# Row stages of attention and routing: VectorE one step behind TensorE, and the router spread over four steps

**Profiler page.** One profiled execution on the slowest core, in us unless ns is written; L12 is line 12 of the kernel. 1 busy time (PEld: TensorE's weight loads), 2 busy tenths in 40 slices (PEclk: granted clock), 3 DMA queues, 4 the chain that ended last, 5 costly groups with the idle time before them and its releaser, 6 DMA issues.

```text
span 228.6 us, 6912 instructions
## 1 busy us (share of the span) xinstructions
PE 198.9 (87%) x2736; PEld 98.7 (43%) x2736; DVE 163.5 (72%) x473; ACT 124.4 (54%) x277; POOL 79.3 (35%) x122
## 2 busy tenths in 40 slices
PE   7989997898889678989998899899979799997980
PEld 2453443353344335643543465344435354454430
DVE  5547969877976688897749788876678942136876
ACT  3392005465745546646668547476675567773370
POOL 7389990102212200102654110055550101616654
PEclk9999998599979999999999999999999999999997
DMA  5255542462223422100000000000000000000001
GB/s 143 56 152 127 139 131 96 129 157 58 83 97 92 118 93 96 49 3 3 16 11 17 11 3 7 3 0 19 24 13 3 3 3 4 11 16 11 0 11 46
DMA packets 16847, 11.74 MB, mean 51 GB/s; under 512 B 4432, under 2 KB 16432, under 8 KB 16816
## 3 DMA queue, kind: packets, MB, share of 16 engines
q1 hardware_dynamic: 15072, 9.58, 15.0%
q0 software_dynamic: 768, 1.57, 2.5%
q10 hardware_dynamic: 976, 0.16, 0.4%
HBM read 1.73 MB, written 1.05 MB: 12 GB/s over the span
## 4 chain that ended last, share of the span: by engine, by line
PE 49%; DVE 26%; POOL 8%; ACT 7%; issue 6%; DMA 1%; SPq 1%; ACTq 0%; DVEq 0%; POOLq 0%
PE PV L719 9%; DVE MX L1105 8%; DVE TOK L1085 5%; PE SM L652 5%; PE SA L697 4%; PE MB L794 3%; PE MB L596 3%; PE MA L794 3%; POOL RS L498 3%; PE SA L691 3%; PE SM L646 3%; DVE ST L1067 2%; PE MA L617 2%; ACT FT L951 2%; PE MB L736 2%
## 5 line engine op out<-in xcount | busy, mean ns | idle before, releaser
L1105 DVE TENSOR_REDUCE MX<-SM 128x1 f32<-128x512 f32 (+5 forms) x192 | 98.6, 552 | 25.8 <-PE SM L652 25.0
L930 ACT ACTIVATE PR<-SA 128x512 f32<-128x512 f32 x136 | 78.2, 599 | 55.8 <-PE SA L697 50.4
L652 PE MATMUL SM<-KS,QS 64*64 64x64 bf16 (+7 forms) x512 | 57.9, 292 | 0.0
L697 PE MATMUL SA<-QS,KS 64*64 64x64 bf16 (+5 forms) x504 | 47.6, 287 | 0.0
L646 PE MATMUL SM<-MSK,identb 64*64 64x64 bf16 (+1 forms) x384 | 41.7, 217 | 6.5 <-DVE MX L1105 6.2
L719 PE MATMUL PV<-PR,VB 128*32 128x256 f32 (+7 forms) x544 | 40.9, 413 | 0.0
L523 POOL TENSOR_TENSOR PROD<-PROD 128x512 f32<-128x512 f32 x12 | 15.3, 1273 | 56.0 <-ACT PROD L967 56.0
L691 PE MATMUL SA<-MSK,identb 64*64 64x128 bf16 (+2 forms) x272 | 30.3, 230 | 2.9 <-ACT PR L930 1.6
L691 PEld LDWEIGHTS SA<-MSK,identb 64*64 64x64 bf16 x272 | 13.7, 106 | 38.4 <-ACT PR L930 24.0
L498 POOL TENSOR_TENSOR RS<-VE,mhalf 128x4 f32<-128x4 f32 (+1 forms) x9 | 8.6, 950 | 54.3 <-DVE VE L1075 54.2
L646 PEld LDWEIGHTS SM<-MSK,identb 64*64 64x64 bf16 x384 | 19.4, 106 | 16.6 <-DVE MX L1105 11.7
(11 more groups left out here) (165 smaller groups left out, 254.0 us busy)
## 6 DMA issues: line engine op xcount, KB each, us to landing
QS<-PT SPq DMA_DIRECT2D x48, 64.0 KB, 2.1
KS<-PT POOLq DMA_DIRECT2D x24, 64.0 KB, 2.3
KS<-PT SPq DMA_DIRECT2D x24, 64.0 KB, 2.1
X<-in_L_attn_x_dram SPq DMA_DIRECT2D x4, 256.0 KB, 3.6
QS<-ZR SPq DMA_DIRECT2D x8, 128.0 KB, 3.1
KS<-ON SPq DMA_DIRECT2D x8, 128.0 KB, 2.9
out_dram<-TOK SPq DMA_DIRECT2D x15, 64.0 KB, 1.5
WE<-in_L_ffn_We_dram SPq DMA_DIRECT2D x1, 512.0 KB, 5.4
```

The source lines that it names most:

```text
L652: last = pe.matmul(bank[SUB * s:SUB * s + SUB, SUB * c * j:SUB * c * (j + 1)], QS[k, b, h, SUB * i:SUB * c], KS[k, b, h, 0:SUB * c], start ...
L697: last = pe.matmul(bank[SUB * s:SUB * s + SUB, at:at + SUB * n], KS[k, b, h, SUB * i:SUB * i + SUB], QS[k, b, h, SUB * q:SUB * (q + n)], s ...
L930: act.activation(PR[:, turn_of % NPR, q:q + m, 0:w], att_bank(u, t)[:, :].rearrange("p (j w) -> p j w", j=m), ACT.Exp, scale=SCALE).then_i ...
L1105: dve.tensor_reduce(MX[:, u % 2, q:q + m, c - 1], SM[F % NSM][:, 0:m * SUB * c].rearrange("p (j w) -> p j w", j=m), AX.X, ALU.max).then_in ...
```

**Starting point.**

| what | value |
|---|---|
| three runs, median | 231.26 us |
| the profiled execution, its own time | 230.39 us |
| span of the profile | 228.6 us |
| TensorE busy | 198.9 us (87%) |
| VectorE busy | 163.5 us (72%) |
| ScalarE busy | 124.4 us (54%) |
| GpSimd busy | 79.3 us (35%) |
| chain that ended last | TensorE 49%, VectorE 26%, GpSimd 8%, ScalarE 7% |

**Computes.**

```python
x = x + attn(layernorm(x))     # 16 heads of 8, causal, softmax; W_dq, W_uq, W_dkv, W_uk, W_uv, W_o
x = x + ffn(layernorm(x))

def ffn(x):                    # 8 experts, the best two of each token
    gates = softmax(x @ Wg + bg)
    topk_gates, topk_idx = top_k(gates, 2)
    topk_gates = topk_gates / sum(topk_gates)
    expert_out = einsum('nd,edo->neo', x, We) + be
    return sum(expert_out[topk_idx] * topk_gates)
```

**Patch.** Three tables are changed and nothing else. VectorE takes the two halves of the attention output, the residual and the router one step behind TensorE's step (`LATE`: oT0, oT1, y, logits from 0 to 1). TensorE's transposes and products move forward by one step (onT, y), by three (x2T, logits). With `y` at 15 and one step late, VectorE's residual and the statistics of the second layernorm stay in step 16, and the variance stays in step 17. The outputs of the second layernorm stay in steps 19 and 20. VectorE's part of the router was in steps 26 (logits, top 8, indices, gates) and 28 (their spread over the experts); it is now in 24 (logits and top 8), 25 (indices), 26 (gates) and 27 (their spread). The values of rows 2 and 3 are projected three steps earlier. The step of a transpose and the step of the next stage that reads it can be seen in the diff.

```diff
-PREP = {2: dict(ln1=33, ln1_var=35, ln1_out=37, ln1_out2=38, xT=44, q=48, k=50, stack=53, v=92),
-        3: dict(ln1=57, ln1_var=59, ln1_out=61, ln1_out2=62, xT=64, q=68, k=72, stack=75, v=140)}
-
-POST = dict(oT0=8, oT1=10, onT=14, y=16, ln2=16, ln2_var=17, ln2_out=19, ln2_out2=20, x2T=24, logits=26, index=26,
-            top=26, gates=26, gates2=28)
+PREP = {2: dict(ln1=33, ln1_var=35, ln1_out=37, ln1_out2=38, xT=44, q=48, k=50, stack=53, v=89),
+        3: dict(ln1=57, ln1_var=59, ln1_out=61, ln1_out2=62, xT=64, q=68, k=72, stack=75, v=137)}
+
+POST = dict(oT0=8, oT1=10, onT=13, y=15, ln2=15, ln2_var=16, ln2_out=19, ln2_out2=20, x2T=21, logits=23, index=24,
+            top=24, gates=26, gates2=27)
...
-LATE = dict(xT=1, q=0, k=2, q_rest=0, k_rest=2, oT0=0, oT1=0, onT=0, y=0, x2T=0, logits=0, v=2, lo=1, hi=0, hi2=1)
+LATE = dict(xT=1, q=0, k=2, q_rest=0, k_rest=2, oT0=1, oT1=1, onT=0, y=1, x2T=0, logits=1, v=2, lo=1, hi=0, hi2=1)
```

**Outcome.** Slower: a run takes 9.3% more time than it did.

| what | before | after |
|---|---|---|
| median (lowest to highest), us | 232.03 (230.92 to 234.15) | 254.02 (252.22 to 255.48) |
| ratio, 95% interval | | 1.093 (1.082 to 1.104) |
| profiled execution, its own time | 230.39 | 253.90 |
| span of the profile | 228.6 | 252.1 |
| mean granted clock of TensorE | 0.971 | 0.909 |

A forecast was written before the change was run, and what follows sets the result against it. Neither TensorE nor VectorE alone was taken as the bound in a row's stages; their waits for each other cost time. Per row 0.6 + 1.4 - 1.2 = +0.8 us, so 231.3 + 2.5 = 233.8 us, range 229.5 to 237.5.

The forecast's parts named there:

- the sum: Per row of stages: 0.6 + 1.4 - 1.2 = +0.8 us, taken as +2.5 us for three rows.
- the new wait at x2T: Step 21: TensorE's transpose of the second layernorm would wait 1.4 us for input VectorE still makes in step 20.
- The router's gain: Spreading VectorE's router work would remove its 1.03 us stall and most of 1.5 us score-bank waits; at most 1.2 us a row.
- The second transpose's wait: Step 10, attention output: first half normalised only after step 9's maximum, so TensorE's wait grows 0.5 to 0.8 us.

**Why the prediction was wrong.**

The forecast was 233.8 us and at most 237.5; the kernel took 254.0 us. The direction was right, the size was not.

**The main cause.** TensorE's stages moved ahead of VectorE's answers, and that cost twice, about as much in falls of TensorE's clock as in waits at the full clock. TensorE asks for the transpose of the second layernorm in step 21, one step behind the step in which VectorE makes its input, and stands idle for 1.8 us in each of three rows. Behind that wait its granted clock falls to 0.50, which is 1.2 GHz for 2.4, in two stretches of each row; sixteen products that took 1.07 us took 1.93 us. The proof of the clock's part is by adding work: with eight matmuls of zeros in the place of the idle time, and no wait removed, the kernel took 245.9 us for 254.0 us; with ScalarE's router exponential a step later as well it took 240.6 us, at a mean clock of 0.97 for 0.91. Cut at the first transpose of each row, the profile of this last kernel is 11.6 us shorter than the changed kernel's from row 0 to the end: that is what the fall of the clock cost. The other 11.1 us over the kernel before are lost at the full clock, in waits, that at x2T (the transpose of the second layernorm) the longest of the new ones.

**One step that failed: the sum had no term for the clock.** The forecast read the new wait at x2T right in kind and nearly in size, and counted it as 1.4 us. What it brought with it, TensorE at half speed behind it, was put at nothing; it cost 3.3 us a row in rows 0 and 1 and 5.0 us in row 2. The profile before had a hint. There too the clock was at 0.66 from 65 to 70 us, behind a microsecond in which TensorE was busy for only 0.49 us and two waits of 0.38 and 0.33 us for VectorE. The Trainium skill says in "TensorE: Matmul & The Clock Gate", "What's actually happening", that the throttled clock is the default and activity releases it. The trace of the changed kernel agrees: in all three rows the fall came behind a wait of 1.82 or 1.83 us, and the clock was back at 1.00 after further work.

**The other step: the waits themselves, 0.8 us a row forecast and 3.9 us measured.** With the clock held a row took 47.74 us for 43.81 us. This alone puts the kernel outside the forecast: 240.6 us, for 237.5 us at most. Three terms were off.

- The router's gain, 1.2 us a row, didn't come. The stalls behind VectorE's maxima were 1.4 us in row 1, for 1.5 us before, each in three pieces. The Trainium skill says in "Perfetto Trace Analysis", "Optimizing Scalar/DVE Operations", that where VectorE isn't saturated but makes other engines idle, breaking up its instructions may let work complete sooner. Here the longest piece fell from 1.0 to 0.6 us, and the row was no shorter. Its stages stand in the steps with the longest maxima; that this is the reason isn't shown. With ScalarE's router exponential in its old step these stalls were 0.8 us, but TensorE then stood 1.4 us for ScalarE, and the row took the same 47.75 us.
- The wait at x2T was 1.82 us where 1.4 us was forecast. The values' product, which stood just ahead of x2T, had been moved three steps forward. With only the router and x2T moved and that product left in place, the wait was 1.36 and 1.37 us, just as forecast, in the two rows that have the product, and 1.83 us in the one that has none.
- The second transpose's wait grew by 0.9 us (0.47 to 1.36 us), where I had 0.6 us.

The rest, 1.2 us a row, had no term and stands mostly around the router; which wait sets it stays open. A slip besides: three rows of 0.8 us are 2.4 us and not 2.5.

**A wait not seen.** ScalarE's router exponential kept its place in step 24 while the VectorE result that it reads moved to the end of that step; in row 1 ScalarE waited 1.25 us for that result, the attention exponentials stood behind, and TensorE stood 1.43 us for them. Moved a step later by itself, it gave back 3.1 us (250.9 us), none of it in rows 0 and 1 of the profile. It isn't the cause of the second halved stretch, which stayed.

**What the two parts did.** The late router with x2T three steps forward, alone, took 242.3 us; the late normalising with the projection a step and the values three steps forward, alone, 239.3 us; together 254.0 us. In the rows whose clock held, the first cost 2.36 us and the second 1.55 us, and together they cost 3.9 us: in these rows the parts simply add. What is over and above comes with the clock, which held in some rows of either part alone and fell in every row of both together. Undoing the late normalising within the whole change gained 0.1 us in row 0 and 1.7 us in row 1 of the profile, but only 0.7 us in the median (253.4 us): x2T's wait stayed at 1.82 us, and the clock fell behind it. The mean clock was lower there (0.894 for 0.909); half of that difference stands ahead of every changed stage, and its cause stays open.

**What to carry to other kernels.**

Before a stage of an in-order engine is moved forward, compare in the trace the end of its input with the time at which the engine would get to its new place; a stage asked for one step behind its producer waits for all of the lag between the engines. Here the fall of the clock doubled the loss, 11.6 us on top of 11.1 us at the full clock: look in the trace at the granted clock behind similar gaps, and if a wait must stay, work that nobody needs may be cheaper than idling (24 matmuls of zeros saved 8 us). To price a fall of the clock, compare the length of a stage with that of a kernel that keeps the clock: span times (1 - clock) gave 5.1 us a row, the comparison 3.3 us. When VectorE is told to take a result later, move every other reader of its answer as well, on ScalarE too.

**What the runs showed of the hardware that I had not expected.**

- The granted clock fell behind idle times of 1.82 us, in row after row of the changed kernel, and behind one of 1.37 us but not behind one of 1.36 us in the same place of another row. The same kernel then differs by several microseconds from one execution to the next: with zeros ahead of x2T it took between 242.2 us (clock 0.975) and 247.3 us (0.941).
- One fall came with a second one. In the changed kernel the clock was back at 0.93 for 100 to 104 us and at 0.50 for the next 4 us, also with the stop for ScalarE removed.
- While TensorE is at half clock, other waits vanish, so the sums of waits look harmless: the changed kernel waited for VectorE's maxima for 4.3 us in all, the kernel before for 6.2 us, and was 22 us faster.
